# Output of a gated two-layer kernel: residual stored early, gated product added in memory by GpSimd's transfers

## The chip, the cores and the metric

The kernel runs on one core of a Trainium2 chip. A core has TensorE (matrix products, PE in the profile), VectorE (DVE), ScalarE (ACT), GpSimd (POOL) and SyncE (SP), which each work through a list of instructions of their own and wait for one another by semaphores. Transfers between SBUF, the memory on the core, and HBM are issued by SyncE, ScalarE and GpSimd and run on 16 DMA engines. The metric is the device time of one execution in microseconds; the kernel before takes 1143.04 us (median of 3 runs, 1142.32 to 1143.87).

## The reference

Two layers of the same form, over 2048 tokens of width 128. Each normalizes x, computes a recurrent state s and a gate g from it, and adds their product to x:

```python
x = L0_attn_x
xn = _layernorm(x, axis=-1)
s = _L0_attn_ref(xn, L0_attn_W)                      # gated recurrence in logs
g = _silu(_L0_ffn_ref(xn, ...))                      # convolution, attention, 8 dense experts
x = x + s * g
xn = _layernorm(x, axis=-1)
s = _L1_attn_ref(xn, ...)                            # gated recurrence, x + W_out(...)
g = _silu(_L1_ffn_ref(xn, ...))                      # 16 experts, the best two of each token
x = x + s * g
return x
```

The second gate is a mixture of experts: each token goes to its two best experts with weights w, an expert computes h = silu(x W1) * (x W3), y = h W2, normalizes y, and the token's output is the weighted sum of its two rows y. The change concerns the last line, x + s * g of the second layer.

## The kernel before, in words

The tokens lie in SBUF as 16 tiles of 128 tokens (one token per partition), in C = 4 chunks of TC = 4 tiles, so a chunk is 128 partitions x 512 fp32, 256 KB. `x_sb` holds the residual. It is loaded at the start, and `add_states` (L1289) adds the first layer's product to it chunk by chunk and counts this in the semaphore `x_ready`; from then on it is only read until the end.

The order of the work is written out by hand: each engine has its list in its own block (SyncE from L493, GpSimd from L639, ScalarE from L753, VectorE from L1046, TensorE from L1549), and counters named by semaphores tie them together. Each queue works in order, so an instruction that waits holds what stands behind it.

The second expert loop runs over NT = 47 tiles of 128 slots. Per tile n, GpSimd gathers the tokens' rows (`gather_slots`, L733), TensorE turns them and multiplies with the expert's weights (L1990, L1999, L2009), ScalarE and VectorE gate and normalize, and GpSimd scatters the rows to `yt_dram` (`scatter_outputs`, L740). SyncE loads the weights of tile n into a ring of four (L624, L625): it waits until TensorE is done with tile n - 4 (`g_mm`), reads the expert's number and issues a load of 512 KB. The states s lie ready in `s1` early in this loop.

The tail begins when all scatters have landed (`y_out`). SyncE and ScalarE load the two rows of each token back, `y1` and `y2`, in four chunks each (`load_rows`, L489). Per chunk ScalarE scales y1 by the first weight (`scale_rows`, L1033), VectorE adds the weighted y2 in place (`mix_rows`, L1529), ScalarE takes the Silu (L1041), and VectorE's `add_experts` (L1536) multiplies with `s1` (L1538) and adds the result onto `x_sb` (L1539), counted in `done`. SyncE stores each chunk of `x_sb` to `out` as `done` allows (L634), and waits for the four stores at the end (`out_done`). VectorE mixes one chunk ahead of the one that it multiplies.

Of the kernel before, what the change touches and what calls it, by code (L numbers as in the profile page):

```python
# [5 lines left out]
ALU = mybir.AluOpType  # L6
# [6 lines left out]
P = 128  # L13
# [3 lines left out]
C = N // CH  # L17
TC = CH // P
# [61 lines left out]
W_RING = 4  # L80
TURNS = [(2,), (3,), (4, 5), *((n + 3,) if n + 3 < NT else () for n in range(3, NT))]
PICK = 32


class Chain:
# [58 lines left out]
def build(nc, x, mats, cols, rows, b2, gains, pick, tri, minus, w1, w2, w_in, w_out, out):  # L144
    with ExitStack() as ctx:
        def sb(name, shape, dt=F32):
            return ctx.enter_context(nc.sbuf_tensor(name, shape, dt))

        def sem(name):
            return ctx.enter_context(nc.semaphore(name))  # L150


        x_sb = sb("x_sb", [P, T, P])
# [25 lines left out]
        b2_sb = sb("b2_sb", [E0, P])  # L179
        pick_sb = sb("pick_sb", [PARTS * PICK, E0 * P], BF16)  # L180
        w_bufs = sb("w_bufs", [P, QUADS, F0])
# [23 lines left out]
        gate_s = sb("gate_s", [P, T])  # L205
        gate_parts = big[:, 8 * N:8 * N + T * PARTS * PICK // 2].bitcast(BF16).rearrange("p (t w) -> p t w", t=T)
        p_stack = xcT[0:PARTS * PICK, 0:N // 2].bitcast(BF16)
        h_relu = big[:, 7 * N:7 * N + 2 * CH].rearrange("p (s q) -> p s q", s=2)
# [10 lines left out]
        s1 = sT[:, :].rearrange("p (t d) -> p t d", t=T)  # L219
        y1 = xcT[:, :].rearrange("p (t d) -> p t d", t=T)  # L220
        y2 = tmpT[:, :].rearrange("p (t d) -> p t d", t=T)
# [120 lines left out]
        out_done = sem("out_done")  # L342
# [54 lines left out]
        mixed = sem("mixed")  # L397
        silu1 = sem("silu1")
        done = sem("done")
        sum_mm = sem("sum_mm")  # L400
        sum_used = sem("sum_used")
        sum_dve = sem("sum_dve")
# [2 lines left out]
        x_ready = sem("x_ready")  # L405
# [79 lines left out]
        def load_rows(eng, k, y):  # L485

            for c in range(C):
                at = k * N + c * CH
                eng.dma_start(y[:, c * TC:(c + 1) * TC, :],  # L489
                              yt_dram[at:at + CH, :].rearrange("(t p) d -> p t d", p=P)).then_inc(rows_back[c], 16)  # L490

        @block.sync
        def _(sp):  # L493
# [124 lines left out]
                             xn2[:, c * TC:(c + 1) * TC, :]).then_inc(xn_out, 16)  # L618

            sp.wait_ge(te_set, 1)  # L620
            for n in range(NT):
                if n >= W_RING:
                    sp.wait_ge(g_mm, n - W_RING + 1)
                e = sp.value_load(te_i[0:1, bass.ds(n, 1)], min_val=0, max_val=E1 - 1)  # L624
                sp.dma_start(w_ring[:, n % W_RING, :].unsqueeze(1),  # L625
                             w_in[bass.ds(e, 1), :, :].rearrange("e p f -> p e f")).then_inc(w_ring_in[n % W_RING], 16)

            sp.wait_ge(s_gated, C)
            sp.wait_ge(y_out, 16 * NT)
            load_rows(sp, 0, y1)  # L630
            xo = out.rearrange("(t p) d -> p t d", p=P)
            for c in range(C):
                sp.wait_ge(done, c + 1)
                sp.dma_start(xo[:, c * TC:(c + 1) * TC, :], x_sb[:, c * TC:(c + 1) * TC, :]).then_inc(out_done, 16)  # L634
            sp.wait_ge(out_done, 16 * C)


# [1 line left out]
        def _(pool):  # L639
            ch = Chain(pool, pool_chain)  # L640
# [96 lines left out]
            def scatter_outputs(i):  # L737
                pool.wait_ge(y_norm, i + 1)
                for n in GROUPS[i]:
                    pool.indirect_dma_start(yt_dram[:, :], bass.IndirectOffsetOnAxis(ap=dest[:, n:n + 1], axis=0),  # L740
                                            y_ring[:, n % RING, :], None).then_inc(y_out, 16)
# [6 lines left out]
                    scatter_outputs((n - 15) // 4)  # L748
            for i in range((NT - 12) // 4, len(GROUPS)):
                scatter_outputs(i)  # L750


        @block.scalar  # L753
        def _(act):
# [113 lines left out]
            def copy_parts(i):  # L868
# [3 lines left out]
                nc.scalar.copy(p_stack[:, tiles.start * P:tiles.stop * P],  # L872
                               PS[0:PARTS * PICK, S_BANKS[i], 0:w // 2].bitcast(BF16)).then_inc(post_act, 1)

# [171 lines left out]
        def _(dve):  # L1046
            ch = Chain(dve, dve_chain)
            v = nc.vector
# [21 lines left out]
            def chunk(buf, c):  # L1070
                return buf[:, c * TC:(c + 1) * TC, :]
# [118 lines left out]
            def split_gates(i):  # L1190
                dve.wait_ge(pp_ready, 2 * i + 1)
                at = G_TILES[i]
                for p in range(PARTS):
                    part = gate_parts[:, at, p * PICK:p * PICK + E0]
                    rest = gate_p if p == 0 else gate_rest
# [339 lines left out]

            def add_experts(c):  # L1536
                dve.wait_ge(silu1, c + 1)
                ch.step(v.tensor_tensor(chunk(y2, c), chunk(y2, c), chunk(s1, c), ALU.mult))  # L1538
                v.tensor_tensor(chunk(x_sb, c), chunk(x_sb, c), chunk(y2, c), ALU.add).then_inc(done, 1)  # L1539

            mix_rows(0)
            for c in range(C):
                if c + 1 < C:
                    mix_rows(c + 1)
                add_experts(c)
# [3 lines left out]
        def _(pe):  # L1549
# [173 lines left out]
            def turn_parts(i):  # L1723
                for t in range(S_TILES[i].start, S_TILES[i].stop):
                    at = (t - S_TILES[i].start) * P // 2
                    last = pe.transpose(PS[0:PARTS * PICK, S_BANKS[i], at:at + P // 2].bitcast(BF16),
                                        gate_parts[:, t, :], ident_bf[:, :])
# [369 lines left out]
```

## Time and profile before

| | |
|---|---|
| median of 3 runs | 1143.04 us (1142.32 to 1143.87) |
| profiled execution | 1142.35 us, span 1140.6 us |
| busy, share of the span | PE 1061.9 us (93%), DVE 895.0 (78%), ACT 813.9 (71%), POOL 339.4 (30%) |
| chain that ended last, shares | PE 54%, DVE 33%, ACT 4%, DMA 4%, issue 3%, POOL 2% |
| second expert loop | about 971 to 1115 us, TensorE busy all the time in its middle |
| tail | 1120 to 1140.6 us, no work for TensorE |

The span is the time from the first to the last instruction of the profiled execution; the execution's own time is 1.75 us longer. The busy share of an engine is an average over stages with different limits. In the attention and the two expert loops TensorE or VectorE sets the pace; in the tail, where the change lies, TensorE has nothing to do, and the rows below show who ends last there.

### The profile page before, as it was taken

Reading aid. Unit: us, or ns where it says so; the run is one execution under the profiler, and the core shown is the slowest. Engines: PE = TensorE matmul, PEld = TensorE weight load, DVE = VectorE, ACT = ScalarE, POOL = GpSimd, SP = SyncE. Lnnn points to the kernel's source line nnn. Section 1 sums busy time; section 2 is a strip of 40 time slices with the busy share of each in tenths; the row PEclk is TensorE's granted clock in tenths of the full one; section 3 lists DMA queues with packets and bytes.
Section 4 is the critical chain, followed back from the end, with each engine's and each line's share of the span. In section 5 each row is a group of like instructions: output and inputs, shape, how many; then the busy total and the mean of one; then the engine's idle time right before and its main releaser. Section 6 shows DMA issues by size and latency. Waiting matters only on the chain.

```text
span 1140.6 us, 23357 instructions
## 1 busy us (share of the span) xinstructions
PE 1061.9 (93%) x8385; PEld 454.9 (40%) x8385; DVE 895.0 (78%) x1413; ACT 813.9 (71%) x1484; POOL 339.4 (30%) x790
## 2 busy tenths in 40 slices
PE   5879999999999999999999999999999979899990
PEld 2312222222222222222222345444444444899990
DVE  3599999999999999999999854333335879756665
ACT  2669999999999999999999854433334566254553
POOL 1386663223432234322232211000000001556762
PEclk9979999999999999999999999999999979999995
DMA  3312222012111121200101115000000002477754
GB/s 118 140 41 62 63 74 51 26 38 63 37 37 30 31 64 35 46 26 17 49 22 32 58 53 230 28 10 19 18 18 18 20 19 71 142 206 235 240 180 127
DMA packets 61446, 79.73 MB, mean 70 GB/s; under 512 B 28610, under 2 KB 39850, under 8 KB 60818
## 3 DMA queue, kind: packets, MB, share of 16 engines
q1 hardware_dynamic: 48370, 62.56, 18.4%
q0 software_dynamic: 10208, 13.45, 4.7%
q10 hardware_dynamic: 2758, 2.28, 0.7%
q8 instruction: 67, 1.10, 0.4%
q14 instruction: 43, 0.35, 0.1%
HBM read 60.83 MB, written 17.37 MB: 69 GB/s over the span
## 4 chain that ended last, share of the span: by engine, by line
PE 54%; DVE 33%; ACT 4%; DMA 4%; issue 3%; POOL 2%; SPq 0%; ACTq 0%; DVEq 0%; POOLq 0%
DVE mx L1112 29%; PE PS L1669 10%; PE PS L1806 10%; PE PS L1796 10%; PE PS L1999 7%; PE PS L1652 6%; PE PS L2009 3%; PE PS L1637 3%; PE PS L1565 1%; DMA x_sb<-in_x 1%; PE PS L1774 1%; ACT xn L847 1%; PE PS L1978 1%; DMA tmpT<-yt_dram 1%; DMA late<-xn_dram,gate_p 1%
## 5 line engine op out<-in xcount | busy, mean ns | idle before, releaser
L1112 DVE TENSOR_REDUCE mx<-PS 128x1 f32<-128x1024 f32 x512 | 584.8, 1210 | 7.3 <-PE PS L1637 7.3
L1637 PE MATMUL PS<-big 56*128 56x512 bf16 x1024 | 202.8, 384 | 10.4 <-DVE mx L1112 6.4
L1652 PE MATMUL PS<-big 59*128 59x512 bf16 x1024 | 208.8, 390 | 1.1 <-DMA big<-m_dram 1.1
L847 ACT ACTIVATE ctx_sb<-PS 128x512 f32<-128x512 f32 x344 | 184.2, 597 | 14.0 <-PE PS L1652 5.2
L847 ACT ACTIVATE xn<-PS 128x512 f32<-128x512 f32 x340 | 182.0, 596 | 13.2 <-PE PS L1652 4.4
L847 ACT ACTIVATE xnT<-PS 128x512 f32<-128x512 f32 x340 | 182.0, 596 | 11.8 <-PE PS L1652 2.9
L1242 DVE TENSOR_TENSOR ctx_sb<-big,PS 128x512 f32<-128x512 f32 x128 | 87.8, 686 | 115.5 <-PE PS L1806 70.4
L899 ACT ACTIVATE big<-PS,col_sb 128x512 f32<-128x512 f32 x128 | 87.8, 687 | 123.1 <-PE PS L1796 113.1
L668 POOL TENSOR_SCALAR m_top<-mx 128x1 f32<-128x1 f32 x256 | 72.4, 287 | 346.6 <-DVE mx L1112 346.5
L733 POOL DMA_INDIRECT late<-xn_dram,gate_p x47 | 54.9, 1168 | 308.5 <-DVE gate_p L1443 271.5
L1652 PEld LDWEIGHTS PS<-big 59*128 59x128 bf16 x1024 | 55.3, 93 | 212.2 <-ACT xn L847 60.8
L1806 PE MATMUL PS<-ctx_sb,w_bufs 128*128 128x512 f32 x256 | 131.5, 595 | 1.3 <-DVE ctx_sb L1242 1.3
L1796 PE MATMUL PS<-big,w_bufs 128*128 128x512 f32 x256 | 131.9, 597 | 0.1
L1669 PE MATMUL PS<-ctx_sb,v_cols 128*32 128x256 f32 x1376 | 110.6, 394 | 3.9 <-ACT o_sum L854 3.9
L1669 PE MATMUL PS<-xnT,v_cols 128*32 128x256 f32 x1360 | 108.7, 391 | 3.9 <-ACT o_sum L854 3.9
L1669 PE MATMUL PS<-xn,v_cols 128*32 128x256 f32 x1360 | 108.4, 391 | 3.9 <-ACT o_sum L854 3.9
L1999 PE MATMUL PS<-big 128*128 128x128 f32 x752 | 92.0, 275 | 2.5 <-ACT big L1001 2.1
L1999 PEld LDWEIGHTS PS<-big 128*128 128x128 f32 x752 | 87.7, 192 | 3.2 <-issue 3.2
L1806 PEld LDWEIGHTS PS<-ctx_sb,w_bufs 128*128 128x128 f32 x256 | 48.5, 191 | 64.0 <-issue 58.4
L1796 PEld LDWEIGHTS PS<-big,w_bufs 128*128 128x128 f32 x256 | 48.3, 192 | 53.3 <-issue 51.7
L1007 ACT ACTIVATE v_cols<-PS 128x512 f32<-128x512 f32 x47 | 28.1, 597 | 49.6 <-PE PS L1999 49.4
L1637 PEld LDWEIGHTS PS<-big 56*128 56x128 bf16 x1024 | 52.1, 94 | 28.0 <-DVE mx L1112 15.4
(252 smaller groups left out, 1041.4 us busy)
## 6 DMA issues: line engine op xcount, KB each, us to landing
big<-in_w_in SPq DMA_DIRECT2D x47, 512.0 KB
o_dram<-o_sum SPq DMA_DIRECT2D x32, 256.0 KB, 2.0
big<-parts_dram POOLq DMA_DIRECT2D x42, 128.0 KB, 4.6
w_bufs<-in_w SPq DMA_DIRECT2D x16, 256.0 KB, 2.6
big<-in_w_out SPq DMA_DIRECT2D x2, 2048.0 KB, 10.2
w_bufs<-o_dram SPq DMA_DIRECT2D x24, 128.0 KB, 2.7
big<-parts_dram SPq DMA_DIRECT2D x62, 48.0 KB
big<-m_dram SPq DMA_DIRECT2D x128, 3.0 KB
```

What stands on the lines that cost most here:

```text
L668: ch.did(nc.gpsimd.tensor_scalar(m_top[:, u:u + 1], mx[:, b % 2, 2 * u:2 * u + 1], mx[:, b % 2, 2 * u + 1:2 * u + 2], None, ALU.max))
L733: pool.indirect_dma_start(xt[:, n % XT, :], None, xn_dram[:, :], bass.IndirectOffsetOnAxis(ap=token[:, n:n + 1], axis=0))\
L847: nc.scalar.activation(probs[i % SLOTS][:, r, :], PS[:, SB + n % SLOTS, :], ACT.Exp, scale=DH ** -0.5).then_inc(exp_done, 1)
L899: nc.scalar.activation(h_relu[:, f % 2, :], PS[:, HB + f % 2, :], ACT.Relu, bias=col_sb[:, bass.ds(COLS["b1"][0] + e * FT + f, 1)]).then_i ...
L1112: v.tensor_reduce(mx[:, b % 2, 2 * u + half:2 * u + half + 1], PS[:, MB + 2 * half:MB + 2 * half + 2, :].rearrange("p b n -> p (b n)"), AX ...
L1242: v.tensor_tensor(h_wt[:, f, :], h_relu[:, f % 2, :], PS[:, PB + slot, :], ALU.mult)\
L1637: mm = pe.matmul(PS[:, MB + 2 * half + k, :], q_all[rows_of, h, t * P:(t + 1) * P], k_all[rows_of, h, half * CH:(half + 1) * CH], start=Tr ...
L1652: pe.matmul(PS[:, SB + n % SLOTS, :], k_all[rows_of, h, at:at + P], q_all[rows_of, h, qc * CH:(qc + 1) * CH], start=True, stop=True).then_ ...
L1669: mm = pe.matmul(PS[VW * r:VW * (r + 1), PVB, at], v_cols[:, v_at:v_at + VW], probs[i % SLOTS][:, r, at], start=(odd == 0 and s == 0 and h ...
L1796: pe.matmul(PS[:, HB + f % 2, :], w1_buf[:, par, f * P:(f + 1) * P], x1T[:, c * CH:(c + 1) * CH], start=True, stop=True).then_inc(h_mm, 1)
L1806: pe.matmul(PS[:, c, :], w2_buf[:, par, f * P:(f + 1) * P], h_wt[:, f, :], start=(isinstance(e, int) and e == 0 and f == 0), stop=last and ...
L1999: mm = pe.matmul(PS[:, b + n % 2, f:f + P], w_ring[:, n % W_RING, w + f:w + f + P], xtT[:, n % 4, :], start=True, stop=True)
```

## The change

Residual and gated product no longer meet on VectorE. `x_sb` is stored to `out` chunk by chunk during the second expert loop, by SyncE behind the weight loads of tiles 12, 16, 20 and 24 (`KEPT`), counted in a new semaphore `x_out`. VectorE's `add_experts` only multiplies, in place in `y2`, and counts `done` there. GpSimd, at the end of its list, waits for `x_out` once and then per chunk for `done`, and issues a transfer from `y2` to `out` that adds onto what lies in memory. SyncE's four stores at the end are gone; it waits for `x_out` and for the four adding transfers.

```diff
+KEPT = (12, 16, 20, 24)
...
+            xo = out.rearrange("(t p) d -> p t d", p=P)
             for n in range(NT):
                 if n >= W_RING:
                     sp.wait_ge(g_mm, n - W_RING + 1)
                 e = sp.value_load(te_i[0:1, bass.ds(n, 1)], min_val=0, max_val=E1 - 1)
                 sp.dma_start(w_ring[:, n % W_RING, :].unsqueeze(1),
                              w_in[bass.ds(e, 1), :, :].rearrange("e p f -> p e f")).then_inc(w_ring_in[n % W_RING], 16)
+                if n in KEPT:
+                    c = KEPT.index(n)
+                    sp.wait_ge(x_ready, c + 1)
+                    sp.dma_start(xo[:, c * TC:(c + 1) * TC, :], x_sb[:, c * TC:(c + 1) * TC, :]).then_inc(x_out, 16)
 
             sp.wait_ge(s_gated, C)
             sp.wait_ge(y_out, 16 * NT)
             load_rows(sp, 0, y1)
-            xo = out.rearrange("(t p) d -> p t d", p=P)
-            for c in range(C):
-                sp.wait_ge(done, c + 1)
-                sp.dma_start(xo[:, c * TC:(c + 1) * TC, :], x_sb[:, c * TC:(c + 1) * TC, :]).then_inc(out_done, 16)
+            sp.wait_ge(x_out, 16 * C)
             sp.wait_ge(out_done, 16 * C)
...
             for i in range((NT - 12) // 4, len(GROUPS)):
                 scatter_outputs(i)
+
+            added = out.rearrange("(t p) d -> p t d", p=P)
+            pool.wait_ge(x_out, 16 * C)
+            for c in range(C):
+                pool.wait_ge(done, c + 1)
+                pool.dma_start(added[:, c * TC:(c + 1) * TC, :], y2[:, c * TC:(c + 1) * TC, :], accum_op=ALU.add)\
+                    .then_inc(out_done, 16)
...
             def add_experts(c):
                 dve.wait_ge(silu1, c + 1)
-                ch.step(v.tensor_tensor(chunk(y2, c), chunk(y2, c), chunk(s1, c), ALU.mult))
-                v.tensor_tensor(chunk(x_sb, c), chunk(x_sb, c), chunk(y2, c), ALU.add).then_inc(done, 1)
+                v.tensor_tensor(chunk(y2, c), chunk(y2, c), chunk(s1, c), ALU.mult).then_inc(done, 1)
```

VectorE's list ended like this before (`tmpT` is the buffer of `y2`, `sT` that of `s1`, `xcT` that of `y1`; the words in brackets are the semaphores that an instruction waits for):

```order
L1538 TENSOR_TENSOR tmpT<-tmpT,sT 128x512 [waits silu1,dve_chain]
L1539 TENSOR_TENSOR x_sb<-x_sb,tmpT 128x512 [waits dve_chain]
L1529 SCALAR_TENSOR_TENSOR tmpT<-tmpT,v_cols,xcT 128x128 [waits rows_scaled,rows_back3]
L1529 SCALAR_TENSOR_TENSOR tmpT<-tmpT,v_cols,xcT 128x128 [waits rows_scaled] x3
L1538 TENSOR_TENSOR tmpT<-tmpT,sT 128x512 [waits silu1,dve_chain]
L1539 TENSOR_TENSOR x_sb<-x_sb,tmpT 128x512 [waits dve_chain]
L1538 TENSOR_TENSOR tmpT<-tmpT,sT 128x512 [waits silu1]
L1539 TENSOR_TENSOR x_sb<-x_sb,tmpT 128x512 [waits dve_chain]
```

and ends like this now, from the same product on (L1549 is the product, L1540 the mix):

```order
L1549 TENSOR_TENSOR tmpT<-tmpT,sT 128x512 [waits silu1,dve_chain]
L1540 SCALAR_TENSOR_TENSOR tmpT<-tmpT,v_cols,xcT 128x128 [waits rows_scaled,rows_back3]
L1540 SCALAR_TENSOR_TENSOR tmpT<-tmpT,v_cols,xcT 128x128 [waits rows_scaled] x3
L1549 TENSOR_TENSOR tmpT<-tmpT,sT 128x512 [waits silu1,dve_chain]
L1549 TENSOR_TENSOR tmpT<-tmpT,sT 128x512 [waits silu1]
```

The adds onto `x_sb` are gone, and the products follow the mixes directly. GpSimd's list, which before ended with the last scatter, now ends so:

```order
L744 DMA yt_dram<-xnT,gate_p 12160x128 [waits y_norm]
L744 DMA yt_dram<-xnT,gate_p 12160x128
L744 DMA yt_dram<-xnT,gate_p 12160x128 [waits y_norm]
L760 DMA out<-tmpT 128x4x128 [waits done,x_out]
L760 DMA out<-tmpT 128x4x128 [waits done] x3
```

The four adding transfers (L760) stand behind the last scatter, each behind the one before it. On SyncE, at tile 12 in the expert loop, the list reads now:

```order
L628 DMA big<-in_w_in 128x1024
L633 DMA out<-x_sb 128x4x128 [waits x_ready]
L627 TENSOR_LOAD te_i [waits g_mm]
L627 ISA x2
L628 ISA
L628 DMA big<-in_w_in 128x1024
```

The store of a chunk of `x_sb` (L633) stands between two weight loads (L628); before, the next expert's number was read (`TENSOR_LOAD`) right behind the load.

## Rows read from the trace of the kernel before

**Rows 1.** The chain that ended last, from 1119 us: start us, us, what.

```profile
1119.95 2.23 DMA yt_dram<-xnT,gate_p
...
1123.32 7.07 DMA tmpT<-yt_dram
...
1137.14 0.69 DVE x_sb L1539
```

**Rows 2.** SyncE's waits from 985 us: line, releaser, total us, times, longest.

```profile
SPq L624 <- PE PS L1999: 74.3, 39, 4.3
...
SPq L634 <- DVE x_sb L1539: 12.4, 4, 7.5
SPq L145 <- DMA out<-x_sb: 1.9, 1, 1.9
```

**Rows 3.** Order in time, the tail: start, us, engine, line, operation, [idle before].

```profile
1119.95 0.97 POOL L740 DMA_INDIRECT yt_dram<-xnT,gate_p  x1 [0.30 <-issue]
...
1130.33 0.69 DVE L1538 TENSOR_TENSOR tmpT<-tmpT,sT 128x512 f32<-128x512 f32 x1 [0.23 <-ACT tmpT L1041]
1130.41 1.28 ACT L1033 ACTIVATE xcT<-xcT,v_cols 128x128 f32<-128x128 f32 x4 [0.18 <-DMA tmpT<-yt_dram]
1131.06 0.69 DVE L1539 TENSOR_TENSOR x_sb<-x_sb,tmpT 128x512 f32<-128x512 f32 x1
1131.59 0.61 ACT L1041 ACTIVATE tmpT<-tmpT 128x512 f32<-128x512 f32 x1
1131.66 1.13 DVE L1529 SCALAR_TENSOR_TENSOR tmpT<-tmpT,v_cols,xcT 128x128 f32<-128x128 f32 x4
...
1132.11 1.26 ACT L1033 ACTIVATE xcT<-xcT,v_cols 128x128 f32<-128x128 f32 x4
...
1134.04 1.13 DVE L1529 SCALAR_TENSOR_TENSOR tmpT<-tmpT,v_cols,xcT 128x128 f32<-128x128 f32 x4
...
1135.21 0.63 ACT L1041 ACTIVATE tmpT<-tmpT 128x512 f32<-128x512 f32 x1 [1.32 <-DVE tmpT L1529]
...
1137.14 0.69 DVE L1539 TENSOR_TENSOR x_sb<-x_sb,tmpT 128x512 f32<-128x512 f32 x1
```

**Rows 4.** Order in time from 1137 us: SyncE's issue of the last store.

```profile
1137.86 0.37 SPq L634 DMA_DIRECT2D out<-x_sb  x1
```

**Rows 5.** DMA issues: engine, operation, count, KB each, median us to landing.

```profile
big<-parts_dram POOLq DMA_DIRECT2D x42, 128.0 KB, 4.6
w_bufs<-in_w SPq DMA_DIRECT2D x16, 256.0 KB, 2.6
...
big<-parts_dram POOLq DMA_DIRECT2D x60, 24.0 KB, 2.1
...
out<-x_sb SPq DMA_DIRECT2D x4, 256.0 KB, 2.3
...
big<-parts_dram POOLq DMA_DIRECT2D x30, 8.0 KB, 2.1
```

**Rows 6.** GpSimd's groups by line: busy us, mean ns of one, idle before.

```profile
L465 POOL DMA_DIRECT2D big<-parts_dram x90 | 51.5, 611 | 38.8 <-DMA parts_dram<-big 38.8
L740 POOL DMA_INDIRECT yt_dram<-xnT,gate_p x47 | 46.1, 980 | 19.3 <-issue 13.7 <-DVE xnT L1497 5.6
L482 POOL DMA_DIRECT2D big<-parts_dram x42 | 28.7, 682 | 1.2 <-issue 1.2
```

**Rows 7.** Order in time from 962 us, VectorE and GpSimd.

```profile
962.65 2.28 DVE L1429 SCALAR_TENSOR_TENSOR sT<-tmpT,sT 128x2048 f32<-128x2048 f32 x1
...
963.60 2.31 POOL L733 DMA_INDIRECT late<-xn_dram,gate_p  x1 [271.47 <-DVE gate_p L1443]
```

**Rows 8.** A stretch of the loop: busy us of each engine, clock, DMA, GB/s.

```profile
1030.00:1070.00 40.00, 40.00 (x361) 40.00 (x360) 24.76 (x78) 22.50 (x40) 27.35 (x28) 1.00 0.79 239
```

**Rows 9.** The chain again, two turns of the loop (L1999 runs once a turn).

```profile
1050.23 1.79 PE PS L1999 x16
...
1053.02 1.79 PE PS L1999 x16
```

More of the change, by code:

```diff
@@ L399, in build @@
         done = sem("done")
+        x_out = sem("x_out")
         sum_mm = sem("sum_mm")
```

## The prediction

> **What bounds the kernel now.** I read the chain that ended last first, since the change touches the last 20 us of the span and four places in the second expert loop. In its last stretch the chain is POOL's final scatter of expert rows, landing 2.23 us after it starts at 1119.95; then ScalarE's and SyncE's loads of these rows (7.07 us of waiting for a landing up to 1130.4); then short steps of ScalarE and VectorE, the last of them VectorE's add of 0.69 us that begins at 1137.14 [rows 1]. SyncE's own waits come next: they tell what the stores meet. In the loop SyncE waits 74.3 us in 39 times for TensorE, that is 1.9 us ahead of each weight load; at the end it waits 12.4 us in four times for VectorE's adds, and the program's end waits 1.9 us for the last store to land [rows 2]. The order in time of the tail gives the durations: a product takes 0.69 us, an add 0.69, four scaled adds (the mix) 1.13, four scalings on ScalarE 1.28, a Silu 0.61 [rows 3]. From 1130.3 on VectorE has no gap worth naming: mix, product and add follow each other up to 1137.83, and SyncE issues the last store at 1137.86 [rows 3, 4]. So the tail is bound by VectorE until 1137.83, then by one store: 2.3 us from issue to landing [rows 5], which makes 1140.16, and 0.44 us more to the span's end at 1140.6.
>
> **VectorE's part of the change.** Four adds of 0.69 us go. I follow the tail without them. The first product ends at 1130.33 + 0.69 = 1131.02, as before. The third mix then starts there and not at 1131.66; its last tile waits for ScalarE's scalings of that chunk, 1130.41 + 1.28 = 1131.69, so it ends at about 1132.1. The second product needs the second Silu, 1131.59 + 0.61 = 1132.20, and with a tenth for the signal it ends at 1133.0. The fourth mix starts there, its last scaling was over at 1132.11 + 1.26 = 1133.37, so its own 1.13 us decide: 1134.1. The third product ends at 1134.7. The fourth Silu starts when the fourth mix ends (as it does now, 1135.21 against 1134.04 + 1.13), ends at 1134.75, and the fourth product ends at 1135.55 [rows 3]. VectorE is through 2.28 us earlier, not the 2.76 us of four adds, because the second product and the third mix come to wait for ScalarE. The four products, which now release the transfers, end at 1131.0, 1133.0, 1134.7 and 1135.55.
>
> **The transfers that take the adds' place.** Each of the four is issued by POOL, which has had nothing to do since its last scatter ended at 1120.92 [rows 3]. Two costs aren't in the trace: POOL's time for an accumulating transfer, g, and the time from there to its landing, l.
>
> For g the nearest rows are POOL's plain transfers: 0.61 us on average where one moves 24 or 8 rows of 1 KB (19 on average over 90), 0.68 us for 128 such rows, and 0.98 us for an indirect one of 128 rows [rows 5, 6]. A chunk here is 256 KB in 512 rows of 512 bytes. From 19 to 128 rows the direct ones grow by 0.07 us, so 512 rows would be 0.68 + 384 x 0.65 ns = 0.93 us. The floor is 0.68 (rows cost nothing), the ceiling four times the indirect one, 3.9 us (all of it is per row). I take 1.2 us: the extrapolated 0.93 and the indirect 0.98 are the nearest, and an accumulating row has one more read to describe.
>
> For l the floor is the plain store of the same bytes: 2.3 us less the 0.37 us of its issue, 1.9 us [rows 4, 5]. The ceiling is a load of the same size and then the store, one after the other: 2.6 + 1.9 = 4.5 us [rows 5]. I take the middle, 3.2 us, since the read of the old row must precede each write but rows can follow one another.
>
> The sum: POOL begins at 1131.05, 1133.05, 1134.75, and for the fourth at 1134.75 + 1.2 + 0.3 (the gap it leaves between two transfers, as ahead of the scatter at 1119.95 [rows 3]) = 1136.25, which is later than the product at 1135.55. It is through at 1137.45, the data land at 1140.65, and 0.44 us on the span ends at 1141.1: 0.5 us later than 1140.6. The gain of 2.28 us on VectorE is spent on 0.7 us of queueing behind the third transfer, 0.83 us more at the issue (1.2 for 0.37) and 1.3 us more in flight. With both floors the last transfer starts at 1135.73 and the span ends at 1138.75 (-1.85 us); with the floor of g and the ceiling of l at 1141.35; with my g and the ceiling of l at 1142.4 (+1.8 us); with both ceilings POOL is the bound and it ends at 1152.5 (+11.9 us).
>
> The Trainium skill has a rule that speaks against this part, in Collectives: The Full Stack, "The bandwidth ceiling: the fold count and why AG ≠ RS ≠ AR": an add in the DMA engines costs two source reads, not adder time, so twice the read descriptors for each byte delivered. No run here shows it yet; by that rule the moving part of a store would at most double, which is far from two whole transfers in a row and lies within the bounds above.
>
> **A shared port.** POOL's first gather took 2.31 us and not 0.98: it started at 963.60 while VectorE ran a 2.28 us operation on two SBUF operands from 962.65 on, and ended 0.98 us after that one's end at 964.93 [rows 6, 7]. VectorE's products and mixes in the tail have two SBUF operands also. If the same holds, the third transfer, begun at 1134.75, can be held until the fourth product ends at 1135.55, and the fourth comes up to 0.8 us later: +1.3 us in all. In the loop, scatters beside such operations of 0.3 us average 0.98 us [rows 6], so I take nothing for it and keep 0.8 us in the range.
>
> The Trainium skill, SBUF — State Buffer, "SBUF: two separate sides", says that an operation of VectorE with two SBUF inputs shuts GpSimd out only where GpSimd's instruction itself reads SBUF. The gather reads its row numbers there, so row and rule agree; a plain accumulating transfer reads none, and by that rule the 0.8 us would be nothing.
>
> **The four early stores.** They stand behind the weight loads of turns 12, 16, 20 and 24. Each adds 0.37 us of issue on SyncE's queue, and its wait for the residual was fulfilled long before the loop. Queued behind it are the next weight loads, for which TensorE waits; but SyncE is idle 1.9 us ahead of each of them [rows 2], so 0.37 us is covered. The DMA engines are 0.79 busy in the middle of the loop at 239 GB/s, with TensorE busy for all 40 of 40 us [rows 8]; 256 KB in each 11.2 us (four turns of 2.79 us [rows 9]) adds 23 GB/s, a tenth. I cost them at nothing. If the cover were gone, a store of 2.3 us less the 1.9 us of slack, 0.4 us four times, would cost 1.6 us. SyncE's last wait for these four stores is long fulfilled.
>
> **The rivals.**
> First, POOL becomes the bound (slower): the descriptors cost time per row, and four transfers stand in line on its queue. The end is then 1131.05 + 4g + 0.9 + 3.2 + 0.44. It decides by more than 0.2% (2.3 us, about what a measurement of this kernel can tell from no change) from g = 1.83 us on; at 2.6 us the time is +5.4 us, 1148.4, at 3.9 us +10.6 us, 1153.6. For it speaks the indirect row's 0.98 us for a quarter of the rows, against it the 0.07 us for 109 rows more.
> Second, the transfers themselves are the bound (slower): old row, sum and write don't overlap from chunk to chunk, each takes s. The end is 1131.05 + 1.2 + 4s + 0.44; it passes +2.3 us at s = 2.55 us, and at 3.2 us it is 1145.5, so the time 1147.9. Against it: a plain store of a chunk takes 1.9 us with its fixed part.
> Third, the stores in the loop hold TensorE up: 1.6 us on top of my 0.5, 1145.1. Against it stands the slack of 1.9 us.
> Fourth, a real gain: both floors give 1143.04 - 1.85 = 1141.2, which is still within 0.2%; a gain over that needs a cost that I count as common (the loads' landing, the 0.44 us at the end) to shrink as well.
> That the change doesn't do what it says is excluded by the order: the adds are gone from VectorE's end, and POOL's four transfers stand at POOL's.
>
> **How the numbers follow.** The profiled execution took 1142.35 us, with 1.75 us around its span of 1140.6; with the span at 1141.1 it would take 1142.85. The median of the three runs is 0.69 us above the profiled one, so the forecast is 1143.04 + 0.5 = 1143.5. Its own range, by the bounds with g below 1.8 us, is 1141.2 to 1145.3. Chances: the forecast 0.61; POOL as the bound 0.18; the transfers as the bound 0.13; the loop held up 0.04 (half of it beyond 0.2%); the gain 0.04. Slower by over 0.2% is 0.18 + 0.13 + 0.02 = 0.33, faster 0.04, the rest 0.63. The range takes in the case of the transfers and the nearer half of POOL's: 1141.2 to 1149.
>
> **What would show it.** In the profile after: VectorE's last product should end near 1135.5; four transfers on POOL of about 1.2 us, the fourth starting 0.3 us behind the third; the fourth landing about 3 us after POOL is through; in the loop SyncE's wait per weight load down by 0.1 us on average and TensorE without gaps. I'd be wrong if POOL's transfers took 2 us or more each, if they landed ever later behind POOL's ends (the queue of transfers grows), or if TensorE's turns from 12 on grew longer than 2.8 us.

## The result: slower by 0.6%, and the profile after

The changed kernel takes 1150.3 us (median of 6 runs, 1147.52 to 1151.16) against 1142.68 us for the kernel before in the same runs: a ratio of 1.0063, 95% interval 1.0049 to 1.0077, or 5.6 to 8.8 us. The forecast was 1143.5 us, range 1141.2 to 1149. The profiled execution took 1150.13 us, its span is 1148.3 us.

The tail after, in order of time (start, us, engine, line, operation; L744 is the last scatter, L1549 the product, L760 the adding transfer), to be laid beside [rows 3]:

```profile
1122.11 0.97 POOL L744 DMA_INDIRECT yt_dram<-xnT,gate_p  x1 [0.30 <-issue]
...
1132.24 0.69 DVE L1549 TENSOR_TENSOR tmpT<-tmpT,sT 128x512 f32<-128x512 f32 x1 [0.23 <-ACT tmpT L1052]
...
1133.54 1.44 POOL L760 DMA_DIRECT2D out<-tmpT  x1 [10.46 <-DVE tmpT L1549]
...
1134.23 0.69 DVE L1549 TENSOR_TENSOR tmpT<-tmpT,sT 128x512 f32<-128x512 f32 x1 [0.24 <-ACT tmpT L1052]
...
1135.23 1.31 POOL L760 DMA_DIRECT2D out<-tmpT  x1 [0.24 <-DVE tmpT L1549]
1135.92 1.44 DVE L1549 TENSOR_TENSOR tmpT<-tmpT,sT 128x512 f32<-128x512 f32 x2
...
1137.81 2.57 POOL L760 DMA_DIRECT2D out<-tmpT  x2 [1.27 <-DVE tmpT L1549]
```

The last scatter starts 2.16 us later than before, ahead of everything in the tail (an experiment below settles that). Counted from there, VectorE's last product ends at 1137.36 - 1122.11 = 15.25 us, where its last add ended at 1137.83 - 1119.95 = 17.88 us: VectorE gained 2.6 us. GpSimd is through with the fourth transfer at 1140.38, 3.0 us behind the last product. And then 7.9 us pass to the end of the span. Who waits there is seen in SyncE's waits (line, releaser, total us, times, longest; compare [rows 2]):

```profile
SPq L627 <- PE PS L2009: 72.8, 40, 4.3
...
SPq L639 <- DMA out<-tmpT: 17.6, 1, 17.6
SPq L146 <- PEq L146: 4.0, 1, 4.0
```

SyncE waits for the adding transfers (L639), and when they have landed it waits 4.0 us more at line 146, the line that ends the program, where all engines meet. Before, this second wait was 0.2 us:

```profile
SPq L145 <- PEq L145: 0.2, 1, 0.2
```

The releaser named in the changed kernel, TensorE, had been at that line for 27 us. The instructions of the line itself tell who came last (engine's queue, operation, count: duration in ns, first and last start in us):

```profile
L146 POOLq EVENT_SEMAPHORE  x2: 17/17/17, 1148.1 to 1148.2; - x2
L146 PEldq DRAIN  x1: 805/805/805, 1117.1 to 1117.1; - x1
L146 ACTq DRAIN  x1: 663/663/663, 1136.0 to 1136.0; - x1
L146 DVEq DRAIN  x1: 730/730/730, 1136.7 to 1136.7; - x1
L146 POOLq DRAIN  x1: 9887/9887/9887, 1138.2 to 1138.2; - x1
...
L146 SPq DRAIN  x1: 13/13/13, 1144.3 to 1144.3; - x1
```

Each engine's list ends with a DRAIN. SyncE's begins at 1144.3, when the data have landed. GpSimd's lasts from 1138.2 to 1148.1, 7.7 us beyond the end of its last transfer at 1140.38, and the span ends 0.2 us later. The same line of the kernel before:

```profile
L145 POOLq DRAIN  x1: 9147/9147/9147, 1119.5 to 1119.5; - x1
...
L145 SPq DRAIN  x1: 13/13/13, 1140.3 to 1140.3; - x1
```

There it ended at 1128.6, also 7.7 us behind GpSimd's last scatter (1120.92), and lay hidden beside the 20 us of the tail. So the tail, from the last scatter's start to the span's end, went from 20.65 to 26.2 us: 2.6 us gained on VectorE; then 3.0 us to GpSimd's end, 7.7 us of drain and 0.2 us in place of the 2.77 us of SyncE's last store.

### The profile page after: what moved, and what is told of

It is laid out like the page before. It is cut to its first block, busy times and chain, and to the rows that moved or that the text cites. A ratio compares the mean times of both kernels' runs of the same rounds, so it can differ in the third digit from the quotient of the medians.

```text
span 1148.3 us, 23359 instructions
## 1 busy us (share of the span) xinstructions
PE 1066.9 (93%) x8385; PEld 456.2 (40%) x8385; DVE 893.0 (78%) x1409; ACT 813.9 (71%) x1484; POOL 343.9 (30%) x794
## 3 DMA queue, kind: packets, MB, share of 16 engines
q10 hardware_dynamic: 2758, 2.28, 0.7%
## 4 chain that ended last, share of the span: by engine, by line
PE 56%; DVE 31%; ACT 4%; DMA 3%; issue 3%; POOL 2%; POOLq 0%; SPq 0%; ACTq 0%; DVEq 0%
DVE mx L1123 28%; PE PS L1806 10%; PE PS L1679 10%; PE PS L1816 10%; PE PS L2009 7%; PE PS L1662 6%; PE PS L2019 3%; PE PS L1647 3%; PE PS L1575 1%; PE PS L1965 1%; PE PS L1581 1%; ACT xn L858 1%; PE PS L1988 1%; PE PS L1795 1%; DMA tmpT<-yt_dram 1%
## 5 line engine op out<-in xcount | busy, mean ns | idle before, releaser
L1806 PE MATMUL PS<-big,w_bufs 128*128 128x512 f32 x256 | 134.6, 608 | 0.0
```

Of the source, the lines that this page charges most:

```text
L1806: pe.matmul(PS[:, HB + f % 2, :], w1_buf[:, par, f * P:(f + 1) * P], x1T[:, c * CH:(c + 1) * CH], start=True, stop=True).then_inc(h_mm, 1)
```

## The experiments

Single executions of one kernel lay up to 10 us apart in these runs, so each effect is read twice: as the ratio of the times with its interval, and in the profile as the tail, which repeats far better. The tail runs from the last scatter's start, the same place in all the programs, to the span's end. Theory A: GpSimd's DRAIN is the end. Theory B: the adding transfers are. Theory C: the loss lies ahead of the tail.

| kernel | last scatter starts | span | tail | ratio of times, interval |
|---|---|---|---|---|
| before | 1119.95 | 1140.6 | 20.65 | 1 |
| changed | 1122.11 | 1148.3 | 26.2 | 1.0063, 1.0049 to 1.0077 |
| changed, again | 1119.58 | 1146.0 | 26.4 | 1.0037, 1.0017 to 1.0057 |
| tiny transfer late | 1116.69 | 1143.4 | 26.7 | 1.0060, 1.0038 to 1.0083 |
| tiny transfer early | 1120.32 | 1140.9 | 20.6 | 0.9995, 0.9975 to 1.0014 |
| wait alone | 1122.52 | 1148.3 | 25.8 | 1.0041, 1.0021 to 1.0062 |
| plain in place of adding | 1117.59 | 1142.1 | 24.5 | 1.0041, 1.0022 to 1.0061 |
| product stored by SyncE | 1121.83 | 1140.0 | 18.2 | 0.9971, 0.9953 to 0.9988 |
| early stores alone | 1116.68 | 1137.4 | 20.7 | 1.0005, 0.9985 to 1.0025 |
| GpSimd adds in SBUF | 1119.22 | 1144.7 | 25.5 | 1.0028, 1.0013 to 1.0043 |
| two chunks added | 1123.65 | 1146.0 | 22.35 | 1.0011, 0.9996 to 1.0026 |
| transfers held back | 1122.55 | 1152.5 | 29.95 | 1.0089, 1.0063 to 1.0116 |
| TensorE adds two chunks | 1121.40 | 1141.6 | 20.2 | 0.9998, 0.9984 to 1.0011 |

### A tiny transfer at the end of GpSimd's list, late and early

Both start from the kernel before. The late one waits for VectorE's last add:

```diff
             for i in range((NT - 12) // 4, len(GROUPS)):
                 scatter_outputs(i)
+            pool.wait_ge(done, C)
+            pool.dma_start(inv_dram[0, 0:1, 0:P], ones_row[:, :]).then_inc(touched, 16)
```

> The kernel before, with one tiny plain transfer (512 bytes, one row) that GpSimd issues at the end of its list, when VectorE's last add is done. Theory A (the end of GpSimd's list: its DRAIN lasts until 7.7 us after the end of its last transfer's work, as it does before, 1120.92 to 1128.65, and after, 1140.38 to 1148.1): GpSimd ends near 1138.5, its drain at 1146.2, the span at 1146.4, so the time is 5.8 us above the kernel before, 1148.5. Theory B (the adding transfers are slow to issue and land): nothing is added here, the tiny transfer lands inside SyncE's last store, so 0 to 1 us. Theory C (the loss lies ahead of the tail, where the last scatter started 2.2 us later in the profile after): 0.

The early one has the same transfer without the wait. In both, SyncE waits at its end for this transfer too (not shown here).

> The same tiny transfer, issued right behind the last scatter, without waiting for VectorE. Theory A: GpSimd ends near 1121.8, its drain near 1129.5, hidden by the tail, which lasts to 1140.6: 0 us against the kernel before. Theories B and C: 0 us too. It tells the place of the transfer from its presence: if it costs 1 us or more, theory A in this form is wrong.

Late, a transfer of 512 bytes lengthens the tail by 6.1 us and the median from 1142.94 to 1148.29 us; early, it costs nothing. In the late one GpSimd and its DRAIN read so:

```profile
1134.77 0.56 POOL L754 DMA_DIRECT2D inv_dram<-ones_row  x1 [17.10 <-DVE x_sb L1543]
```

```profile
L145 POOLq DRAIN  x1: 8422/8422/8422, 1134.7 to 1134.7; - x1
...
L145 SPq DRAIN  x1: 13/13/13, 1137.2 to 1137.2; - x1
```

The transfer is over at 1135.33 and all data have landed when SyncE comes to its end at 1137.2, but GpSimd's drain lasts to 1143.1, 7.8 us behind the transfer. Theory B fails here: nothing is added in memory, and the tail grows by at least as much as in the changed kernel (5.5 us).

### A wait alone

```diff
                 scatter_outputs(i)
+            pool.wait_ge(done, C)
```

> The kernel before with one wait at the end of GpSimd's list, for VectorE's last add, and no work behind it. So far the drain ended 7.7 to 8.1 us behind GpSimd's last instruction, be it a transfer or an add. If the drain cleans up after GpSimd's work (theory A1), the last scatter ended 17 us before, and the span stays, 0 us. If it takes its 7.7 us from the moment GpSimd's list comes to its end, whatever stood there (theory A2), it is over at 1137.9 + 7.7 = 1145.6 on the scale of the profile before, and the tail is 5.2 us longer. Theory B: 0 us.

Theory A2 holds to 0.1 us: the tail grows by 5.15 us. VectorE's last add and GpSimd's DRAIN:

```profile
1139.46 0.69 DVE L1540 TENSOR_TENSOR x_sb<-x_sb,tmpT 128x512 f32<-128x512 f32 x1
```

```profile
L145 POOLq COMPARE_BRANCH  x1: 43/43/43, 1140.2 to 1140.2; - x1
L145 POOLq DRAIN  x1: 7747/7747/7747, 1140.4 to 1140.4; - x1
```

GpSimd's last work lay 17 us back, and still the DRAIN takes 7.75 us from the moment at which the list comes to it. So it doesn't need a transfer or an add ahead of it, and in this kernel a late wait alone puts it on the path.

### Plain transfers in place of the adding ones

```diff
-                pool.dma_start(added[...], y2[...], accum_op=ALU.add)\
+                pool.dma_start(added[...], y2[...])\
```

> The changed kernel with plain transfers from GpSimd in place of the adding ones: the residual is left out of the output. Theory A: GpSimd's work and the drain behind it stay, so the time is within 1 us of the changed kernel, 7 us above the kernel before. Theory B: without the read of the old rows the last data land 1.9 us after GpSimd's end and not 3.7, and the time falls by 1.8 us or more, and far more if the adding is what fills the last 8 us. Theory C: the part ahead of the tail stays, 2.2 us above the kernel before.

The residual is left out of the output. The tail is 24.5 us, 1.7 us shorter than with adding and 3.9 us longer than before. VectorE's third and fourth product, and GpSimd's last two transfers:

```profile
1131.29 1.44 DVE L1549 TENSOR_TENSOR tmpT<-tmpT,sT 128x512 f32<-128x512 f32 x2
...
1132.27 1.50 POOL L760 DMA_DIRECT2D out<-tmpT  x2 [0.90 <-DVE tmpT L1549]
```

The DRAINs of GpSimd and SyncE:

```profile
L146 POOLq DRAIN  x1: 8852/8852/8852, 1133.0 to 1133.0; - x1
...
L146 SPq DRAIN  x1: 13/13/13, 1136.3 to 1136.3; - x1
```

The last data have landed at 1136.3, 5.6 us ahead of the drain's end at 1141.9, so with plain transfers the landing doesn't set the end. What adding costs is mostly GpSimd's time ahead of its end: 1.3 us and not 0.77 for each transfer, and GpSimd is through 1.0 us behind the last product here (1133.77 against 1132.73) instead of 3.0 us. The drain gives a part of that back: it ends 8.1 us behind GpSimd's end here, 7.7 us in the changed kernel. Theory A had put the difference below 1 us; it is 1.7 us, because I held GpSimd's work to be the same in both. By its size alone this is as near to theory B, which asked for 1.8 us or more; what speaks against B is the 5.6 us between the landing and the end.

### The product stored by SyncE

GpSimd's four transfers are taken out, and SyncE stores the product with plain transfers; the residual is left out of the output, so this is no replacement for the kernel.

```diff
             sp.wait_ge(x_out, 16 * C)
+            for c in range(C):
+                sp.wait_ge(done, c + 1)
+                sp.dma_start(xo[...], y2[...]).then_inc(out_done, 16)
             sp.wait_ge(out_done, 16 * C)
```

> The changed kernel with its four last transfers issued by SyncE and plain, so GpSimd's list ends with its last scatter, as before: the residual is left out of the output. Theory A: the whole loss goes and VectorE's 2.28 us are gained, 1140.4 (2.3 us below the kernel before). Theory B: the same 1140.4. Theory C (the stores in the loop or what lies ahead of it cost 2.2 us): no gain, 1142.6.

1139.86 us: the whole loss is gone and 0.3% is gained. The tail is 2.5 us shorter than before. VectorE's part of the prediction (2.28 us) stands by itself here, and the early stores in the loop don't eat it.

### The early stores alone, and the changed kernel again

```diff
+                if n in KEPT:
+                    c = KEPT.index(n)
+                    sp.wait_ge(x_ready, c + 1)
+                    sp.dma_start(xo[...], x_sb[...]).then_inc(x_out, 16)
```

This is all that is added to the kernel before, with a wait for `x_out` ahead of the stores at the end.

> The kernel before, with the four early stores in the second expert loop added and nothing else: the residual is stored, and at the end the sum is stored over it. Theory A and the prediction: 0 us, since SyncE waits 1.9 us ahead of each weight load. Theory C: 2 us above the kernel before, with the last scatter that much later.

The ratio is 1.0005, the tail 20.7 us, and the last scatter starts at 1116.68, the earliest of all. In the loop the stores are seen. They are issued at 1002.5, 1013.6, 1024.8 and 1035.9, so this is the stretch that holds all four, first in the kernel before, then with them (stretch, length, busy us of PE, PEld, DVE, ACT, POOL, TensorE's clock, DMA share, GB/s):

```profile
1000.00:1045.00 45.00, 45.00 (x406) 45.00 (x405) 27.85 (x86) 24.76 (x46) 28.55 (x30) 1.00 0.76 224
```

```profile
1000.00:1045.00 45.00, 45.00 (x405) 45.00 (x405) 28.27 (x88) 24.83 (x45) 30.04 (x31) 1.00 0.87 255
```

255 GB/s and not 224, with TensorE busy all the time in both.

> The changed kernel once more, for one question: in its profile the last scatter starts 2.16 us later than before (1122.11 against 1119.95), ahead of everything that the drain of GpSimd's list (theory A) can move. If that is the spread from execution to execution, the last scatter starts anywhere from 1116 to 1122 in this profile, as it did in the four runs before (1116.69 to 1121.83), and the time is 5.5 us above the kernel before, the tail's own 26.2 less 20.65 us, some 1148.3. If it belongs to the change (theory C), the time is again 7.5 us above.

The tail repeats at 26.4 us, and the last scatter starts at 1119.58, 0.4 us earlier than in the profile before. The 2.16 us ahead of the tail were spread between executions: over all profiles of the table, the last scatter starts at 1120.6 on average in the seven with early stores and at 1120.0 in the six without, and single ones range from 1116.7 to 1123.7. Theory C is out. The median is 1149.09 us in these runs, 6.3 us above the kernel before (the ratio in the table makes it 4.2, with 1.9 to 6.5 for its interval); the first six runs had lain 7.6 us above. The tail's 5.5 us is the better number.

### Two chunks added in memory, two by VectorE

```diff
-            for c in range(C):
+            for c in range(2):
                 pool.wait_ge(done, c + 1)
                 pool.dma_start(added[...], y2[...], accum_op=ALU.add)
...
```

This starts from the changed kernel. Not shown is the rest of the edit: only two chunks are stored early, VectorE adds the last two onto `x_sb`, and SyncE stores these at the end.

> The changed kernel with only the first two chunks added in memory; the other two are added by VectorE and stored by SyncE, as before. GpSimd's second transfer ends near 1134.6 (taken from the times of before: the product ends at 1133.0, 0.3 us to its start, 1.3 us of work). Theory A: the span ends at 1134.6 + 7.9 = 1142.5, 1.9 us later than before; it follows GpSimd's last transfer. Theory B: VectorE is through at 1136.8, the two adding transfers have landed by 1139.3, so SyncE's last store ends the span at 1139.6, 1 us earlier than before.

GpSimd's second transfer and its drain:

```profile
1136.57 1.32 POOL L765 DMA_DIRECT2D out<-tmpT  x1 [0.22 <-issue]
```

```profile
L146 POOLq DRAIN  x1: 9260/9260/9260, 1136.5 to 1136.5; - x1
...
L146 SPq DRAIN  x1: 13/13/13, 1143.4 to 1143.4; - x1
```

The tail is 1.7 us longer than before (forecast by theory A 1.9, by theory B 1 us shorter). With GpSimd through at 1137.89 its drain ends at 1145.8, 7.9 us behind: the end of the span follows GpSimd's list, while SyncE had come to its end at 1143.4. The times alone could not tell this from no change (1.0011, interval 0.9996 to 1.0026).

### GpSimd adds three chunks in SBUF, without transfers

```diff
+            for i, c in enumerate((0, 1, 2)):
+                pool.wait_ge(product, i + 1)
+                nc.gpsimd.tensor_tensor(x_sb[...], x_sb[...], y2[...], ALU.add).then_inc(pool_done, 1)
```

This starts from the kernel before: VectorE adds the fourth chunk alone, and SyncE stores.

> The kernel before, with the adds of the first three chunks done by GpSimd as instructions on SBUF (1.28 us each for 128 x 512, from its rows in the attention), not by transfers. VectorE's fourth product ends at 1135.55 and its one add at 1136.24, 1.6 us earlier than 1137.83; GpSimd's adds end at 1132.4, 1134.4 and 1136.1. If the 7.7 us of GpSimd's drain belong to its transfers (theory A in this form), the drain is over at 1128.6 as before and the time falls by 1.6 us. If they follow any work at the end of GpSimd's list, the end comes at 1136.1 + 7.9 = 1144.0, 3.4 us later than before. If GpSimd's adds and VectorE's products hold each other up at the port they share, the gain shrinks to 0.

In order of time, VectorE's third mix, GpSimd's first and third add, and VectorE's fourth product; then the DRAINs:

```profile
1129.94 2.14 DVE L1539 SCALAR_TENSOR_TENSOR tmpT<-tmpT,v_cols,xcT 128x128 f32<-128x128 f32 x4
...
1130.11 1.30 POOL L759 TENSOR_TENSOR x_sb<-x_sb,tmpT 128x512 f32<-128x512 f32 x1 [9.93 <-DVE tmpT L1549]
...
1135.43 1.26 POOL L759 TENSOR_TENSOR x_sb<-x_sb,tmpT 128x512 f32<-128x512 f32 x1 [1.36 <-DVE tmpT L1549]
1135.45 1.79 DVE L1551 TENSOR_TENSOR tmpT<-tmpT,sT 128x512 f32<-128x512 f32 x1
```

```profile
L145 POOLq DRAIN  x1: 9065/9065/9065, 1135.4 to 1135.4; - x1
...
L145 SPq DRAIN  x1: 13/13/13, 1140.5 to 1140.5; - x1
```

The drain follows an add as it follows a transfer: 7.8 us behind GpSimd's end at 1136.69. And GpSimd's adds hold VectorE up: its mix takes 2.14 instead of 1.13 us [rows 3] while GpSimd adds, and the last product 1.79 instead of 0.69, while the adds take the 1.28 us that they were expected to take. So even without the drain the gain would be gone (SyncE comes to its end at 1140.5, 21.3 us behind the last scatter's start, where it was at 1140.3 - 1119.95 = 20.35 before). This agrees with the Trainium skill, SBUF — State Buffer, "SBUF: two separate sides": the port that GpSimd and VectorE share is held for a whole instruction by an operation of GpSimd that reads SBUF against one of VectorE with two SBUF inputs.

### The transfers held back until VectorE is done

```diff
             pool.wait_ge(x_out, 16 * C)
+            pool.wait_ge(done, C)
             for c in range(C):
-                pool.wait_ge(done, c + 1)
```

> The changed kernel with all four adding transfers held back until VectorE's last product is done, so that VectorE is idle while GpSimd works. In the changed kernel the third transfer starts 1.2 us after its product, with VectorE at work. If VectorE's operation on two SBUF operands holds it at the shared port (theory D1), the four now follow each other without a gap, 4 x 1.3 = 5.3 us. If it waits for room behind two adding transfers under way (theory D2), a gap of 1 us or more stands ahead of the third again, and 6.5 us pass from the first start to the last end. Theory A: the drain ends 7.7 to 8.1 us behind the last transfer in both cases, the span at 1135.6 + 0.5 + 5.3 (or 6.5) + 7.9 = 1149.3 (or 1150.5) on the scale of the profile before, 9 to 10 us above it.

The four transfers in order of time, GpSimd's DRAIN, and SyncE's wait at the end:

```profile
1138.37 5.38 POOL L760 DMA_DIRECT2D out<-tmpT  x4 [14.85 <-DVE tmpT L1549]
```

```profile
L146 POOLq DRAIN  x1: 11744/11744/11744, 1140.5 to 1140.5; - x1
```

```profile
SPq L146 <- PEq L146: 4.0, 1, 4.0
```

Four transfers in 5.38 us, 1.34 us each, without a gap: D2, too little room behind two transfers, falls. In the changed kernel the third one starts only behind VectorE's fourth product. That fits D1, but with plain transfers the third started 0.3 us behind its product while the fourth ran (1132.27 against 1131.29 + 0.69), and in the changed kernel itself the second adding transfer started at 1135.23, in the middle of VectorE's fourth mix (1134.84 to 1135.97), so an operation of VectorE alone doesn't explain it. Why the third adding transfer is held stays open; it is worth about 1 us.

The tail is 9.3 us longer than before, as forecast, but the drain ended 8.5 us behind GpSimd's end, the longest seen and more than the 7.7 to 8.1 of the forecast. Measured from the landing of GpSimd's last transfer (1148.2) it ended 4.1 us behind; so it did in the changed kernel, in its repetition and with two chunks added, where the distance from GpSimd's end was 7.7, 7.9 and 7.9 us. With plain transfers 5.8 us lay between landing and drain's end, with the tiny one 6.2. So there may be a second bound: no end sooner than some 4 us behind the landing of an adding transfer. Only here do the two come clearly apart, 1143.75 + 7.75 = 1151.5 against 1148.2 + 4.1 = 1152.3, and the drain ended at 1152.3. That is one run, and with plain transfers the drain was 0.3 us beyond 7.75 without such a reason, so the second bound isn't shown. In the changed kernel both give 1148.1, and the 7.75 us are enough by themselves.

### Adding on TensorE

```diff
+            for c in range(2):
+                pe.matmul(PS[:, S1B + c, :], ident, x_sb[...], start=True, stop=False)
+            for c in range(2):
+                pe.wait_ge(product, c + 1)
+                pe.matmul(PS[:, S1B + c, :], ident, y2[...], start=False, stop=True).then_inc(joined_mm, 1)
...
+                    act.wait_ge(joined_mm, c - 1)
+                    nc.scalar.copy(x_sb[...], PS[:, S1B + c - 2, :]).then_inc(joined, 1)
```

This looks for a place for the add that doesn't end GpSimd's list late.

> The kernel before with the residual of the first two chunks added on TensorE, which is idle in the tail: the chunk of the residual and then the product go through the identity into one bank, and ScalarE copies the sum back behind its third and fourth Silu. GpSimd's list ends with the last scatter as before. VectorE loses two adds; ScalarE's copy behind the third Silu holds the fourth up by 0.4 us. VectorE is through at 1136.8 instead of 1137.83 and the tail is 1 us shorter, 19.6 us from the last scatter's start to the span's end; the time falls by 1 us, less than the runs can tell, so the profile's tail decides. If theory A is wrong and any use of an engine late in the tail costs 7.7 us at the end, the tail grows by 5 us or more.

TensorE's two products through the identity and VectorE's last add, in order of time:

```profile
1132.53 3.88 PE L2047 MATMUL PS<-tmpT,mat_sb 128*128 128x512 f32 x4 [13.64 <-DVE tmpT L1546]
...
1137.37 0.69 DVE L1549 TENSOR_TENSOR x_sb<-x_sb,tmpT 128x512 f32<-128x512 f32 x1
```

VectorE is through 16.7 us behind the last scatter's start instead of 17.9, as forecast, but the tail shrinks only by 0.45 us: the four stores are now issued within 2.9 us instead of 6.5, and the last takes 3.1 us to land instead of 2.3. The times show no difference (0.9998). Late work on TensorE and ScalarE doesn't cost 7.7 us at the end: of the engines tried it is GpSimd's list that does. No kernel that keeps the whole computation was measurably faster than the one before.

## Why the prediction was wrong

**VectorE's part was right.** Products were to end 2.28 us earlier; the tail of the kernel with the product stored by SyncE is 2.5 us shorter, and VectorE's end in the changed kernel lies 2.6 us earlier.

**GpSimd's time g was a tenth low, its start was wrong.** Forecast 1.2 us, measured 1.3 to 1.4 (5.38 us for four). The near hit is partly luck: a plain transfer of 512 rows took 0.77 us where I had extrapolated 0.93, so adding costs some 0.57 us more and not the 0.27 that I left for it. I let the fourth start 0.3 us behind the third, with the third at the third product's end; the third was held 1.2 us. GpSimd was through 3.0 us behind the last product, where the sum had 1137.45 - 1135.55 = 1.9.

**The flight l was near.** Forecast 3.2 us; in the changed kernel SyncE's wait for the landing ended some 0.2 us ahead of its DRAIN at 1144.3, 3.7 us behind GpSimd's end at 1140.38. The time from issue to landing, the median of the four (compare [rows 5]):

```profile
out<-tmpT POOLq DMA_DIRECT2D x4, 256.0 KB, 4.6
```

The data move more slowly than with plain transfers. Here are the eight microseconds of the adding transfers in the changed kernel, where they don't stand back to back; the four adding ones in a row, held back until VectorE is done; and the last two plain ones:

```profile
1135.50:1143.50 8.00, 0.00 (x0) 0.00 (x0) 1.81 (x4) 0.95 (x2) 3.60 (x3) 0.50 1.21 130
```

```profile
1140.50:1147.50 7.00, 0.00 (x0) 0.00 (x0) 0.00 (x0) 0.00 (x0) 3.25 (x3) 0.50 1.34 147
```

```profile
1133.50:1135.50 2.00, 0.00 (x0) 0.00 (x0) 0.00 (x0) 0.00 (x0) 0.27 (x1) 0.50 0.85 252
```

In a row this is 147 against 252 GB/s, 0.58 of the rate. The rule cited from the Trainium skill, Collectives: The Full Stack, "The bandwidth ceiling: the fold count and why AG ≠ RS ≠ AR", that an add costs a second source read and so about half the rate, points the same way; that the second read is the reason here is not shown by a run. Had the landing set the end, the tail would have been 1144.3 - 1122.11 + 0.2 = 22.4 us, 1.7 us longer than before, within my own range: the terms of the sum missed by 1.2 us together.

**The step that failed is the last one.** I took the 0.44 us from the last landing to the span's end as a common cost, "0.44 us on the span ends". It isn't: measured, the span ended 4.3 us behind the last landing. The program ends when every engine's list has ended, and GpSimd's ends with a DRAIN of 7.7 us that before lay beside the tail. From its end to the landing there were 1140.2 - 1128.6 = 11.6 us of cover, and the change moved the end of GpSimd's list by 17.3 us against the last scatter. The price is 3.8 us, SyncE's wait of 4.0 us at the end in place of 0.2, and makes the tail 5.5 us longer instead of 1.7. The chance of 0.31 that I gave to GpSimd or the transfers as the bound doesn't save it: both rivals had other mechanisms and prices. The second's transfers in a row were there, at 1.8 us each (7.0 us for four held back) under its threshold of 2.55, and the drain covers even that.

**The loop was right.** TensorE has no gaps in its middle, SyncE's wait per load fell from 74.3 / 39 = 1.9 to 72.8 / 40 = 1.8 us, and the early stores alone cost nothing. My remark on the shared port put up to 0.8 us on the table; 1.2 us came, from a cause left open.

**How it could have been seen.** The DRAIN stood in the trace of before, in the instructions of the line that ends the program. I looked for what is busy at the end and who waits for whom, and SyncE's 0.2 us at that line told me that nothing was there. A list's end has to be read engine by engine: when it comes, how long it takes, and how much of that is covered.

## What to carry to other kernels

Before giving GpSimd anything to do (a transfer, an add, even a wait) at the end of a kernel, read its DRAIN at the line that ends the program: here it ended 7.7 to 8.5 us behind GpSimd's last work, or behind the wait where that came last, so GpSimd had to be through some 8 us ahead of everybody else. Work that was moved off a busy engine has to be priced up to the end of the receiving engine's list, not only to its result. And here adding in memory moved the data at 0.58 of the rate of plain transfers; as the last step it lost, and no run here has a place where it won.

## What the runs showed of the hardware that I had not expected

- GpSimd's DRAIN at the end of its list took 7.75 us from its start where nothing was under way on GpSimd for 17 us (1140.4 to 1148.1 in the kernel with a wait alone), and ended 7.7 to 8.5 us behind GpSimd's last instruction in the others. VectorE's took 0.73 us, ScalarE's 0.66, SyncE's 0.01.
- Its start in the trace can lie ahead of the end of GpSimd's last instruction (1138.2 against 1140.38), so its duration alone overstates it.
- An adding transfer of 512 rows of 512 bytes occupied GpSimd for 1.3 us, a plain one for 0.77 us.
- From GpSimd's start of the first adding transfer (1133.54) no data moved until 1135.5, 2 us; then four chunks took 8.0 us, and 7.0 us where GpSimd issued them in a row.
- In the four profiles with adding transfers the DRAIN ended 4.1 us behind the landing of the last one, while its distance from GpSimd's last instruction went from 7.7 to 8.5 us.
